# Moving steps in a decoder layer's order: sum transposes, row statistics, cross-attention queries and the first loads

### Which function is being tuned?

```python
def bitnet_linear(x, weight, scale_param):          # self-attention: q, k, v and o
    s = jnp.maximum(jnp.mean(jnp.abs(weight), axis=1), 1e-08)
    y = jnp.einsum('bsi,oi->bso', x, jnp.sign(weight / s[:, None]))
    return y * (s * scale_param)[None, None, :]
...
scores = jnp.einsum('bhqd,bhkd->bhqk', q, k) / np.sqrt(HEAD_DIM)   # 32 heads of 32, 8 key heads
out = jnp.einsum('bhqk,bhkd->bhqd', jax.nn.softmax(scores, axis=-1), v)
...
C_q = Q @ Wq_d; C_kv = K @ Wkv_d                     # cross-attention: 1024 to 128, 1024 to 64
CqWqk = (C_q @ W_qk).reshape(b, n, H, LKV)           # 16 heads of 64
attn = jax.nn.softmax(jnp.einsum('bnhl,bkl->bhnk', CqWqk, C_kv) / jnp.sqrt(LKV), axis=-1)
out = jnp.einsum('bhnk,bkhd->bnhd', attn, (C_kv @ Wv_u).reshape(b, nkv, H, HD))
...
P = x @ U1; Hd = P @ V1 + b1                         # feed-forward: rank 256, 2752 inner
out = ((silu(gate) * up) @ U2) @ V2 + b2             # gate, up are the halves of Hd
```

### What does the change do?

Steps of ORDER are put in other places. "sum_turn", "recip_turn" and "finish" of a unit come 1, 4 and 5 steps after its sums, where they came 1, 2 and 3 steps after. The loads, norms and turns of the next rows stand in other slots, in the last group also the split of the key weight and the norms of the cross-attention rows. The small VectorE step of such a norm ("bias") stands one step ahead of its ScalarE step ("apply"), where both were one step. In cross-attention "xq" goes to the first step of a unit and the turn to the second; "xfin" isn't issued at the last step but one of a group, and the first norm of the group after next stands between "lowq" and "lowq_out". The loads of row tiles 0 and 1 are issued ahead of those of the scales, and the scales are turned after two norms.

```diff
-TURN_SLOTS = (34, 35, 36, 37, 41, 42, 43, 44)
+TURN_SLOTS = (34, 35, 36, 37, 42, 43, 44, 45)
+LAST_TURN_SLOTS = (34, 35, 36, 37, 40, 42, 43, 44)
...
-        if finish and n % XUH != 1:
+        if finish and n % XUH != 1 and n + 2 != heads:
...
-    order = [("ones",), ("scales",), row(0), ("wload", QB), row(1), row(2), row(3), ("scales_out",)]
-    order += [norm(0), norm(1)] + signs(QB) + [("wload", 0), norm(2)] + whole_turn(0) + [norm(3)] + flip_sign(QB)
+    order = [("ones",), row(0), row(1), ("scales_load",), ("wload", QB), row(2), row(3), norm(0), norm(1)]
+    order += [("scales",), ("scales_out",)] + signs(QB) + [("wload", 0), norm(2)] + whole_turn(0) + [norm(3)] + flip_sign(QB)
...
-            for m, at in enumerate((7, 13, 21, 23) if g else (15, 20, 24, 31)):
+            for m, at in enumerate((8, 16, 24, 31) if g else (15, 20, 24, 31)):
                 put(at, ("load", "x", g + 1, m))
-                put(at + 5, ("norm", "x", g + 1, m))
+                put(at + (5 if m < 3 else 9), ("norm", "x", g + 1, m))
...
-                put(46 + c * 18 // len(chunks), *part)
+                put(47 + c * 17 // len(chunks), *part)
...
-            put(40, ("raw_split", 1))
+            put(45, ("raw_split", 1))
...
-                    put(TURN_SLOTS[2 * m + h], *turn("c", 0, m, h))
-            for m, (at, norm_at) in enumerate(((38, 44), (42, 48), (45, 50), (46, 51))):
+                    put(LAST_TURN_SLOTS[2 * m + h], *turn("c", 0, m, h))
+            for m, (at, norm_at) in enumerate(((38, 48), (43, 50), (45, 51), (47, 52))):
                 put(at, ("load", "y", 0, m))
                 put(norm_at, ("norm", "y", 0, m))
-                put(norm_at + 3, ("apply", "y", 0, m))
+                put(norm_at + 4, ("bias", "y", 0, m))
+                put(norm_at + 5, ("apply", "y", 0, m))
             for c in range(KB):
-                put(46 + c, ("lowkv", 0, c))
-            put(46 + KB - 1, ("lowkv_out", 0))
+                put(47 + c, ("lowkv", 0, c))
+            put(47 + KB - 1, ("lowkv_out", 0))
...
-                        for k, piece in enumerate(("sum_turn", "recip_turn", "finish")):
-                            ends[i + 1 + k] = (piece, (s - 1) // GB)
+                        for k, piece in ((1, "sum_turn"), (4, "recip_turn"), (5, "finish")):
+                            ends[i + k] = (piece, (s - 1) // GB)
...
-            order += late[0] + late[1] + [("raw_split", 0), ("o_load", g, 1), ("load", "y", 1, 0)] + o_parts(g, 0)[0]
+            order += [("raw_split", 0)] + late[0] + late[1] + [("o_load", g, 1), ("load", "y", 1, 0)] + o_parts(g, 0)[0]
...
-                side[j * XUH] = [turn(g + 1, j, 0)]
+                side[j * XUH] = [whole("xq", g, j + 2)] if j + 2 < XPAIRS else []
                 if j + 1 < TILES:
                     side[j * XUH].append([("norm", "y", g + 1, j + 1)])
+                side[j * XUH + 1] = [turn(g + 1, j, 0)]
...
-            if j + 2 < XPAIRS:
-                side[j * XUH + (1 if g + 1 < NG or j < TILES else 0)] = [whole("xq", g, j + 2)]
+            elif j + 2 < XPAIRS:
+                side[j * XUH] = [whole("xq", g, j + 2)]
...
-            side[(XPAIRS - 1) * XUH + 1] = [[("norm", "y", g + 2, 0)]]
...
-            side[(XPAIRS - 1) * XUH + 1] = [[("norm", "z", 0, 0)]]
...
-                side.setdefault(j * XUH, []).append(z_turn(0, 2 * j))
                 if j + 1 < TILES:
                     side[j * XUH].append([("norm", "z", 0, j + 1)])
+                side.setdefault(j * XUH + 1, []).append(z_turn(0, 2 * j))
...
-        fill = turn(g + 1, XPAIRS - 1, 1) + whole("lowq", g + 1) if g + 1 < NG else down_piece(0, 0, 0) + down_piece(0, 0, 2)
+        if g + 1 < NG:
+            first_norm = ("norm", "y", g + 2, 0) if g + 2 < NG else ("norm", "z", 0, 0)
+            fill = turn(g + 1, XPAIRS - 1, 1) + [("lowq", g + 1), first_norm, ("lowq_out", g + 1)]
+        else:
+            fill = down_piece(0, 0, 0) + down_piece(0, 0, 2)
```

More of the change, by code:

```diff
@@ L1393, in vector_program @@
                 t.then_inc(sem["split_lo"], 1)
-            elif kind == "apply":
+            elif kind == "bias":
                 k = NORM[("norm", *at)]
@@ L1740, in sync_program @@
         for kind, *at in ORDER:
-            if kind == "scales":
+            if kind == "scales_load":
                 for src, n, to in ((qs, KB, 0), (ks, KT, QB), (vs, KT, VB), (os_, KB, OB)):
```

### What did one profiled run look like?

One profiled execution on the slowest core, in us unless ns is written; L12 is line 12 of the kernel. 1 busy time (PEld: TensorE's weight loads), 2 busy tenths in 40 slices (PEclk: granted clock), 3 DMA queues, 4 the chain that ended last, 5 costly groups with the idle time before them and its releaser, 6 DMA issues.

```text
span 1391.8 us, 22537 instructions
## 1 busy us (share of the span) xinstructions
PE 1330.3 (96%) x8377; PEld 956.8 (69%) x8377; DVE 907.3 (65%) x1612; ACT 713.1 (51%) x1593; POOL 513.8 (37%) x448
## 2 busy tenths in 40 slices
PE   5899999999999999899999999999999999999999
PEld 3555465645565556557777777778888888888887
DVE  6688466836683668568687685864745755764576
ACT  4476504640464146528678585875545444454452
POOL 2057504861586147702121121223522422432230
PEclk9999999999999999999999999999999999999999
DMA  5754534253325244356646465476201300310202
GB/s 159 196 162 124 137 95 117 82 131 98 108 78 145 84 130 123 92 177 172 174 121 183 116 171 161 121 206 219 65 0 46 136 0 1 121 61 1 106 1 106
DMA packets 95105, 157.62 MB, mean 113 GB/s; under 512 B 9942, under 2 KB 49172, under 8 KB 94996
## 3 DMA queue, kind: packets, MB, share of 16 engines
q1 hardware_dynamic: 94996, 156.17, 38.8%
HBM read 82.21 MB, written 25.17 MB: 77 GB/s over the span
## 4 chain that ended last, share of the span: by engine, by line
PE 77%; DVE 10%; DMA 4%; issue 3%; ACT 3%; SPq 1%; POOL 1%; DVEq 0%; ACTq 0%; POOLq 0%
PE bank L1090 16%; PE bank L1104 8%; PE bank L1000 7%; PE bank L876 6%; PE bank L910 4%; PE bank L925 4%; PE bank L890 3%; PE bank L1117 3%; PE bank L1071 3%; PE bank L958 3%; PE bank L832 3%; PE bank L985 3%; PE bank L940 2%; PE bank L851 2%; PE bank L970 2%
## 5 line engine op out<-in xcount | busy, mean ns | idle before, releaser
L1678 POOL TENSOR_TENSOR fold<-wide 128x512 f32<-128x512 f32 x128 | 164.1, 1288 | 234.3 <-ACT wide L1172 212.9
L1172 ACT ACTIVATE wide<-bank 128x512 f32<-128x512 f32 x256 | 151.0, 596 | 134.5 <-PE bank L910 132.7
L1733 POOL TENSOR_TENSOR v_lo<-v_all,v_hi 128x512 fp32r<-128x512 f32 (+1 forms) x88 | 123.8, 1408 | 234.7 <-ACT v_hi L1288 234.7
L1469 DVE TENSOR_REDUCE neg_top<-bank 128x2 f32<-128x512 f32 x256 | 168.6, 677 | 35.2 <-PE bank L890 34.3
L910 PE MATMUL bank<-q_stack,k_stack 98*128 98x512 f32 x256 | 137.3, 537 | 5.8 <-ACT wide L1172 5.6
L1090 PE MATMUL bank<-pT_hi,v_hi 128*128 128x512 f32 x344 | 134.2, 390 | 0.2 <-DVE pT_lo L1603 0.2
L1090 PE MATMUL bank<-pT_hi,v_lo 128*128 128x512 f32 x344 | 134.1, 390 | 0.0
L1090 PE MATMUL bank<-pT_lo,v_hi 128*128 128x512 f32 x344 | 133.8, 389 | 0.0
L1313 ACT ACTIVATE inner_hl<-inner 128x512 fp32r<-128x512 f32 (+1 forms) x88 | 55.6, 632 | 132.7 <-DVE inner L1633 126.1
L1189 ACT ACTIVATE wide<-bank,neg_max 128x256 f32<-128x256 f32 x256 | 119.5, 483 | 3.2 <-DVE neg_max L1497 3.2
L1633 DVE SCALAR_TENSOR_TENSOR inner<-bank,b_cols,inner 128x512 f32<-128x512 f32 x84 | 62.8, 748 | 86.4 <-PE bank L1090 83.9
(11 more groups left out here) (187 smaller groups left out, 3045.0 us busy)
## 6 DMA issues: line engine op xcount, KB each, us to landing
q_stack<-hi_lo SPq DMA_DIRECT2D x96, 256.0 KB, 3.7
xin<-x_scratch SPq DMA_DIRECT2D x33, 512.0 KB, 4.6
xq_stack<-xhi_lo SPq DMA_DIRECT2D x128, 128.0 KB, 2.4
x_res<-in_x SPq DMA_DIRECT2D x21, 512.0 KB, 4.2
x_scratch<-x_res SPq DMA_DIRECT2D x16, 512.0 KB, 2.6
xin<-in_ctx SPq DMA_DIRECT2D x16, 512.0 KB, 4.1
x_group<-x_scratch SPq DMA_DIRECT2D x32, 256.0 KB, 3.3
x_scratch<-x_group SPq DMA_DIRECT2D x32, 256.0 KB, 2.4
```

The lines of the kernel that those rows point to most:

```text
L1172: act.activation(PT[m % PT_RING][:, :], tiles[m % 2][:, :], ACT.Exp).then_inc(sem["tile_exped"], 1)
L1469: dve.tensor_reduce(neg_top[U % 2][:, r, b, :], tops[n % 2][:, :].rearrange("p (a b) -> p a b", a=QT), AX.X, ALU.max, negate=True).then_in ...
L1678: pool.tensor_tensor(fold[f % FOLD_RING][:, :], PT[2 * f % PT_RING][:, :], PT[(2 * f + 1) % PT_RING][:, :], ALU.add).then_inc(sem["folded" ...
L1733: pool.tensor_tensor(inner_home(W, 1), inner_gu(f, n), as_f32(inner_home(W, 0)), ALU.subtract).then_inc(sem["iw_lo"], 1)
```

### How long did it take before?

| | |
|---|---|
| time, median of 3 runs | 1398.05 us (1395.53 to 1398.85) |
| profiled execution: its time / its span | 1393.54 us / 1391.8 us |
| TensorE (PE) busy | 1330.3 us, 96% |
| VectorE (DVE) busy | 907.3 us, 65% |
| ScalarE (ACT) busy | 713.1 us, 51% |
| GpSimd (POOL) busy | 513.8 us, 37% |
| TensorE busy, 0 to 100 us | 78.8 of 100 us |
| TensorE busy, 100 to 500 us | 388.5 of 400 us |
| TensorE busy, 500 to 600 us | 92.0 of 100 us |
| TensorE busy, 600 to 900 us | 283.8 of 300 us |
| TensorE busy, 1000 to 1300 us | 300.0 of 300 us |

### What did the forecast say?

TensorE was taken to bound the kernel, busy 1330.3 of 1391.8 us, so at most 61.5 us could be won. Terms summed to 13.5 us, taken as 10 for waits coming back: 1388 us, between 1382 and 1396.

### Faster or slower?

The kernel needs nearly the same time, 0.42% less.

The changed kernel takes 1390.04 us (median of 10 runs, 1387.6 to 1393.46), the kernel before 1395.99 us in 10 runs beside them (1391.92 to 1398.85). The ratio is 0.9958 with a 95% interval of 0.9945 to 0.997, so it is faster by about 5.9 us (4.2 to 7.7).

A forecast was written before the change was run, and what follows sets the result against it.

The forecast's parts named there:

- the term that was to be the largest: Cross-attention: 4.5 us from first products of next queries at group changes, plus 3.5 us from queries made one step earlier.
- 4.5 us for self-attention: Self-attention: a third of TensorE's 14.4 us of waits, 8.8 us for reductions and 5.6 us for exponentials, would be won.
- the transposes of the sums: Self-attention: two steps between them would let reductions pass; counted within the 4.5 us, without a size of its own.
- The start: Kernel start: VectorE's 2.27 us standstill for row 1 should shorten, but the weight comes later; 1 us net.
- The wait of 3.4 us for exponentials: Last self-attention group: three crowded normalisations each waited for a small VectorE step, now issued a step ahead; within the 4.5 us.
- the three waits of 1.5 us at the query product: Cross-attention group changes: row statistics delay VectorE's eviction; put behind the product, they free 4.5 of 4.6 us.
- the queries' copies: Cross-attention: queries one step earlier save most of 4.2 us of copy waits and part of L1553's 3.4 us, 3.5 us.
- The rival that the prediction named: Next two groups: late normalisations make TensorE wait about 2 us for each of eight rows, 1403 us; slower given 0.07.

### Why the prediction came out right, and where its reasons were wrong

The time and its direction held: 1390.04 us were measured where 1388 was forecast, in a range of 1382 to 1396, and the kernel is faster by 0.42% (0.30 to 0.55). The gain held less well than the time: 10 us were forecast, from the 1398.05 us of three runs, and 5.9 us measured, from the 1395.99 us of ten. The reasons held in part: the term that was to be the largest, 8 of the 13.5 us counted, gave 2.2 us at most, and the gain came from two smaller ones. That the time still lay well inside the range owes something to luck.

**The main cause of the gain is in the first three groups of self-attention**, in the slots at which the statistics of the next group's rows stand, with their loads, turns (the transposes of a row tile) and first projections. With those slots alone in the kernel before, it was 3.3 us faster (ratio 0.9976, 0.996 to 0.9992); TensorE's waits for the reductions in the second and third group fell from 3.5 to 1.3 us, exactly as in the whole change. Four waits of 0.54 us vanished, each of which had come where a row's statistics followed right upon a unit's other work on VectorE. The prediction counted 4.5 us for self-attention as a third of 14.4 us of waits (a third is 4.8), and named the transposes of the sums and the last group as what wins them. In the change as it is, neither won anything that the runs show. With the sums alone apart, these waits stayed at 3.5 us, and the time wasn't told from before (ratio 0.9992, 0.9978 to 1.0006). That this term came near in size is luck: its cause was another.

**The start** was counted as 1 us. With the first two rows' loads ahead of the scales as the only change, the kernel was 1.7 us faster (0.4 to 2.9). The forecast saw it rightly: the second row's statistics no longer wait 2.27 us for their load, and the key product begins at 21.2 to 21.7 us, where it began at 22.5 to 23.4 us.

**The last group of self-attention** gave nothing, since the change paid back what it won. The wait of 3.4 us for exponentials vanished as forecast. Its reading was sound: before, ScalarE stood idle ahead of a normalisation until VectorE's small step (L1398) was done, in this line 2.04 us, and the changed kernel has no such wait there; which of the moved steps took it away was not tried.

```profile
565.13 1.24 ACT L1203 ACTIVATE xin<-xin,bn 128x1024 f32<-128x1024 f32 x1 [2.04 <-DVE bn L1398]
```

But the split of the key weight had been moved to two slots ahead of the product that needs it. That product now waits 2.4 us, and behind that idle time the granted clock falls to its lower level for a while (0.85 and 0.81 of full in the mean of two windows of 5 us). With the split put back to its old slot this wait and this stretch of half clock were gone, the last group with what follows up to the first cross-attention score took 172.1 us in place of 175.8, and the kernel was about 2.9 us faster than the change as it is, give or take 2.8. Three waits for actT_lo of 0.7 to 1.3 us at the turns of the cross-attention rows, 3.1 us in all, stay in the changed kernel and hardly change with the split put back (3.0 us); they were 0.7 us before.

**Cross-attention is where the prediction failed.** It counted 4.5 us for the three waits of 1.5 us at the query product, since VectorE's statistics stood ahead of the eviction for which that product waited, plus 3.5 us for the queries' copies. With this part alone the time wasn't told from before (ratio 0.9995, 0.9984 to 1.0005, so at most 2.2 us of gain). The step that failed was to look at who was last at the wait, and not at which step gives the bank. Two banks go round in the order of the list, so the query product takes the bank that was taken two uses earlier. Before, that use was the turn and scaling of the last pair of heads but one. The change moved it behind the product, and so the bank now comes from an earlier step, the first half of the turn of the next group's last context row tile, which was itself moved one step later. Its eviction needs ScalarE (from 679.6 us at the first change of group) and then VectorE (from 680.2 us), and TensorE waits the same 1.5 us three times. With only that turn put back to the first step of the last unit, the three waits vanished and the kernel took 1383.56 us, 5.9 us less than the change by their ratios (0.9916 against 0.9958), give or take 2.6.

The waits for the queries' copies did fall, from 4.2 to 1.5 us, and those for L1553 from 3.4 us to none, but no gain is seen from it: in the stretch of scores (307.5 us before, 307.9 after) TensorE's busy time rose by 2.2 us, from 291.5 to 293.7 us. Some 2.0 us of it are at the scores, each of which takes 302 ns in the mean after 297 before. Every trace with the changed order shows 301 to 302 ns, every one with the old 297; why they take longer isn't settled.

The rival that the prediction named, later normalisations that make the transposes of the next groups wait 2 us for each of eight rows, did not come: between 60 and 440 us TensorE waits 1.0 us at the turns after the change (L837 for hT_lo), 0.5 us before. Its price of 1403 us doesn't add up either: sixteen us on the forecast 1388 give 1404, and with the gain gone, on 1398, they give 1414.

The parts measured alone add up to 5.7 us (start 1.7, slots 3.3, cross-attention 0.7, each with an uncertainty of 1.3 to 2.3 us), or 6.8 us with the 1.1 us of the sums, which isn't told from nothing; the whole is 5.9 us. The last group's part was not run by itself. What is not settled is how the sums act together with the slots.

### What carries over to other kernels?

Where a wait ends with an eviction, ask which step hands over the bank, and after a move ask it again: in a ring of two banks a moved step can change the giver for the steps behind it, and a wait of the same length can return under another name. Put long VectorE work (here about 1.8 us of statistics) into the part of a unit where that engine already waits for TensorE, and not behind the unit's own heap of evictions. Keep a weight's split well ahead of its product: five slots later cost some 3 us here.

### What was not expected of the hardware?

The clock at the start varies between executions. Of the 16 key products, which take 0.38 us at full clock, 8 took about 0.63 us in the trace of before, 11 in each of three other traces with the old start, none in three of the four with the new start, and 13 in the fourth. Products of 0.63 us start 0.43 us apart, the others 0.22 us, so they fit the lower of the two clock levels, 1.2 GHz in place of 2.4. They follow upon transposes between which TensorE stood idle again and again; but the traces without a slow product have such transposes too. With 13 of them the products take 6.0 us from first to last start, not 3.25 us, so 2.8 us between two profiles with the same order at the start can come from the clock alone. The Trainium skill (TensorE: Matmul & The Clock Gate, What's actually happening) says that the number of products at the lower clock at the start changes between executions of one kernel; the traces agree, as far as four kernels with the same steps at the start show it (0, 0, 0 and 13).

The row of the granted clock doesn't always show it. With the slots of the next rows' statistics alone changed, 11 key products take some 0.63 us and the window over them reads 1.00; first the product, then that window:

```profile
23.55 0.63 PE L852 MATMUL bank<-hT_lo,signs_qkv 128*128 128x512 f16 x1
```

```profile
23.00:28.00 5.00, 4.85 (x12) 1.79 (x13) 0.91 (x4) 1.35 (x3) 0.00 (x0) 1.00 0.37 136
```

In the trace of before the same products lie in a stretch that reads 0.66 (23 to 28 us). The Trainium skill (TensorE: Matmul & The Clock Gate, Seeing it yourself) warns that the trace's clock events have been unreliable on trn2; this case agrees, with 1.00 in that window over 11 products at half speed. The duration of a product of known shape is the safer reading.
